# Sine products of the rotary step: all four of a unit on GpSimd, none on VectorE

## What was changed

All four sine products of a unit stand in GpSimd's list, each just ahead of the add that uses it; VectorE's two and its function are gone, and the two semaphores of the sines become one. Shapes, buffers, and the order of all the other steps stay.

```diff
--- before.py
+++ after.py
@@ -317,8 +317,7 @@
         s_sw = sem("halves_swapped")
         s_sq = sem("qk_squared")
         s_cos = sem("qk_times_cos")
-        s_sin = sem("first_swapped_times_sin")
-        s_sin2 = sem("last_swapped_times_sin")
+        s_sin = sem("swapped_times_sin")
         s_rot = sem("qk_rotated")
         s_n2 = sem("norms_squared")
         s_ln = sem("norms_log")
@@ -420,10 +419,10 @@
 
         def vector_steps(s):
             return [
-                ("cos", s, 1, 0), ("sw", s, 1, 1), ("cos", s, 1, 1), ("sin", s, 1), ("sw", s, 2, 0),
+                ("cos", s, 1, 0), ("sw", s, 1, 1), ("cos", s, 1, 1), ("sw", s, 2, 0),
                 ("cos", s, 2, 0), ("sw", s, 2, 1), ("cos", s, 2, 1), ("sw", s, 3, 0), ("cos", s, 3, 0),
                 ("sw", s, 3, 1), ("cos", s, 3, 1), ("rp", s, 0), ("att", s - 1, 3), ("fin", s, 0, 0),
-                ("fin", s, 0, 1), ("fin", s, 1, 0), ("fin", s, 1, 1), ("mid", s - 1), ("md", s, 0), ("sin", s, 3),
+                ("fin", s, 0, 1), ("fin", s, 1, 0), ("fin", s, 1, 1), ("mid", s - 1), ("md", s, 0),
                 ("rp", s, 1), ("md", s, 1), ("fin", s, 2, 0), ("fin", s, 2, 1), ("y", s - 1), ("fin", s, 3, 0),
                 ("fin", s, 3, 1), ("att", s, 0), ("md", s, 2), ("p0", s - 1), ("att", s, 1), ("p12", s - 1),
                 ("md", s, 3), ("res", s - 1), ("sw", s + 1, 0, 0), ("sw", s + 1, 0, 1), ("cos", s + 1, 0, 0),
@@ -431,9 +430,8 @@
 
         def gpsimd_steps(s):
             return [
-                ("add", s - 2, 0), ("add", s - 2, 1), ("sin", s - 2, 2), ("add", s - 2, 2),
-                ("add", s - 2, 3), ("w", s - 1, 0),
-                ("sin", s - 1, 0)]
+                ("add", s - 2, 0), ("sin", s - 2, 1), ("add", s - 2, 1), ("sin", s - 2, 2), ("add", s - 2, 2),
+                ("sin", s - 2, 3), ("add", s - 2, 3), ("w", s - 1, 0), ("sin", s - 1, 0)]
 
         def in_order(steps):
 
@@ -583,7 +581,7 @@
 
                 if l > 1:
                     pool.wait_ge(s_cos, QK_STEPS * PER_LAYER * (l - 1))
-                    pool.wait_ge(s_sin2, STEPS // 2 * PER_LAYER * (l - 1))
+                    pool.wait_ge(s_sin, STEPS * PER_LAYER * (l - 1))
                 for k in (2 * part, 2 * part + 1):
                     one = pool.tensor_tensor(tab_sb[l % 2][:, k, :], tab_raw[:, k, :],
                                              scales[:, k, l:l + 1].to_broadcast([P, LOCAL]), ALU.mult)
@@ -601,7 +599,7 @@
 
             def add(u, i):
                 dst = rot[layer(u) % 2][:, :, step_pairs(i), x_window(u)]
-                pool.wait_ge((s_sin, s_sin2)[i % 2], STEPS // 2 * u + i // 2 + 1)
+                pool.wait_ge(s_sin, STEPS * u + i + 1)
                 pool.wait_ge(s_cos, QK_STEPS * u + 2 * i + 2)
                 pool.tensor_tensor(dst, dst, swapped[i % 2].rearrange("p k (a t) -> p k a t", a=STEP_PAIRS), ALU.add
                                    ).then_inc(s_rot, 1)
@@ -1270,14 +1268,6 @@
                                   tab_sb[l % 2][:, k, t:t + UNIT].unsqueeze(1).to_broadcast([P, STEP_PAIRS, UNIT]), ALU.mult
                                   ).then_inc(s_cos, 1)
 
-            def sines(u, i):
-                t = first_token(u)
-                part = swapped[i % 2].rearrange("p k (a t) -> p k a t", a=STEP_PAIRS)
-                table = tab_sb[layer(u) % 2][:, 2:4, t:t + UNIT]
-                dve.wait_ge(s_sq, QK_STEPS * u + 2 * i + 2)
-                dve.tensor_tensor(part, part, table.unsqueeze(2).to_broadcast([P, 2, STEP_PAIRS, UNIT]), ALU.mult
-                                  ).then_inc(s_sin2, 1)
-
             def split_norms(u, a):
 
                 n = 2 * u + a
@@ -1374,7 +1364,7 @@
             dve.wait_ge(a_state, 1)
             for i in range(2):
                 dve.tensor_copy(max_diag[i], diagonal.unsqueeze(1).to_broadcast([P, HEADS // 2, WINDOW]))
-            does = {"sw": swap, "cos": cosines, "sin": sines, "rp": split_norms, "fin": final, "md": maxima, "att": attended,
+            does = {"sw": swap, "cos": cosines, "rp": split_norms, "fin": final, "md": maxima, "att": attended,
                     "mid": mid, "y": normed, "p0": first_product, "p12": last_products, "res": residual}
             for what, *index in in_order(vector_steps):
                 does[what](*index)
```

## What the kernel has to compute

```python
q = l2norm(q) * qs
k = l2norm(k) * ksc
q = q * cos * scale + rotate_half(q) * sin * scale
k = k * cos * inv + rotate_half(k) * sin * inv
out = local_attention(q, k, v)
```

## Where the time went without the edit

| what | value |
|---|---|
| three runs | 545.65 us (median), 538.69 and 599.41 us |
| the profiled execution, its own time | 545.31 us |
| its span (slowest core) | 543.3 us; the eight cores 535.0 to 543.3 us |
| granted TensorE clock, by core | 0.967 to 0.983 |
| TensorE matmul busy | 497.4 us, 92% of the span |
| VectorE busy | 341.1 us, 63% |
| ScalarE busy | 281.0 us, 52% |
| GpSimd busy | 155.0 us, 29% |
| TensorE's share of the chain that ended last | 77% |
| GpSimd's sines, line 599 | 24 instructions, mean 1714 ns |
| GpSimd's adds, line 606 | 48 instructions, mean 1721 ns |
| VectorE's sines, line 1278 | 24 instructions, 896 to 1517 ns, median 1066 ns |
| swaps, line 1262 | 96 instructions, mean 562 ns |

### Its profile

The page is one execution under the profiler, slowest core; times in us unless marked ns, Lnnn a source line. Parts: engine busy times, 40 slices in busy tenths (PEclk is TensorE's granted clock), DMA queues, the critical chain, the costliest instruction groups (busy, mean ns, idle before and its releaser), DMA issues.

```text
span 543.3 us, 12650 instructions; the slowest of 8 cores (535.0 to 543.3 us)
## 1 busy us (share of the span) xinstructions
PE 497.4 (92%) x4960; PEld 323.9 (60%) x4960; DVE 341.1 (63%) x793; ACT 281.0 (52%) x519; POOL 155.0 (29%) x111
## 2 busy tenths in 40 slices
PE   2779999888999999999999999999999999999985
PEld 0333443445767677576675766756767677676663
DVE  4753460376775767757677587676775767757632
ACT  2124345253555564566645655556555574565631
POOL 0211400162530524406235062241531514306100
PEclk9985699999999999999999999999999999999995
DMA  7472000000010003200032000420004000100000
GB/s 212 72 177 95 1 1 1 1 0 2 12 69 1 2 10 110 78 2 1 2 117 79 2 1 2 118 78 1 2 1 118 1 2 2 40 2 1 2 2 15
DMA packets 22668, 19.54 MB, mean 36 GB/s; under 512 B 10580, under 2 KB 19922, under 8 KB 21842
## 3 DMA queue, kind: packets, MB, share of 16 engines
q1 hardware_dynamic: 22610, 18.74, 12.4%
HBM read 18.54 MB, written 0.20 MB: 34 GB/s over the span
## 4 chain that ended last, share of the span: by engine, by line
PE 77%; ACT 9%; DVE 5%; issue 5%; DMA 2%; POOL 1%; SPq 1%; ACTq 0%; POOLq 0%; DVEq 0%
PE ring L808 11%; PE ring L818 8%; PE ring L881 7%; PE bank L892 6%; PE bank L916 5%; PE ring L905 5%; PE ring L836 4%; PE bank L934 4%; PE bank L828 3%; PE ring L875 3%; PE bank L956 3%; ACT L1118 3%; PE bank L730 2%; PE ring L849 2%; PE ring L713 2%
## 5 line engine op out<-in xcount | busy, mean ns | idle before, releaser
L606 POOL TENSOR_TENSOR arena<-arena 128x720 f32<-128x720 f32 x48 | 82.6, 1721 | 83.7 <-DVE arena L1278 81.8
L599 POOL TENSOR_TENSOR arena<-arena,tab_sb 128x720 f32<-128x720 f32 x24 | 41.1, 1714 | 178.6 <-ACT arena L1046 178.6
L1046 ACT ACTIVATE arena<-arena 128x360 f32<-128x360 f32 x96 | 45.7, 499 | 60.2 <-DVE arena L1262 37.6
L808 PE MATMUL ring<-x_sh,w_qk 128*128 128x180 f32 x384 | 73.6, 329 | 2.5 <-DVE arena L1269 2.5
L808 PEld LDWEIGHTS ring<-x_sh,w_qk 128*128 128x128 f32 x384 | 58.7, 189 | 19.2 <-DVE arena L1269 16.9
L1294 DVE SCALAR_TENSOR_TENSOR arena<-ring,arena 128x360 f32<-128x360 f32 x96 | 47.6, 526 | 25.0 <-PE ring L836 24.5
L818 PE MATMUL ring<-wv_sb,x_sh 128*122 128x512 f32 x96 | 49.6, 619 | 6.4 <-DVE arena L1269 6.4
L1262 DVE STREAM_SHUFFLE arena<-ring 128x360 f32<-128x360 f32 x96 | 54.0, 562 | 0.1
L1302 DVE TENSOR_REDUCE arena<-ring 90x8 bf16<-90x512 f32 x48 | 33.0, 687 | 31.3 <-PE ring L858 31.3
L881 PE MATMUL ring<-arena 64*122 64x90 f32 x768 | 52.3, 276 | 0.0
L1269 DVE TENSOR_TENSOR arena<-ring,tab_sb 128x360 f32<-128x360 f32 x96 | 48.7, 518 | 0.3
(11 more groups left out here) (116 smaller groups left out, 746.6 us busy)
## 6 DMA issues: line engine op xcount, KB each, us to landing
w_qk<-in_L_ffn_Wqk SPq DMA_DIRECT2D x6, 1024.0 KB, 4.9
wv_sb<-in_L_ffn_Wv SPq DMA_DIRECT2D x6, 512.0 KB, 4.6
wo_sb<-in_L_ffn_Wo SPq DMA_DIRECT2D x6, 512.0 KB, 4.5
w_sb<-in_L_ffn_W SPq DMA_DIRECT2D x6, 341.0 KB, 3.0
arena<-early SPq DMA_DIRECT2D x1, 768.0 KB
w_sb<-in_L_ffn_W SPq DMA_DIRECT2D x6, 128.0 KB
tab_raw<-rotary SPq DMA_DIRECT2D x1, 720.0 KB, 13.3
arena<-masks SPq DMA_DIRECT2D x1, 528.0 KB
```

The lines of the kernel that those rows point to most:

```text
L606: pool.tensor_tensor(dst, dst, swapped[i % 2].rearrange("p k (a t) -> p k a t", a=STEP_PAIRS), ALU.add).then_inc(s_rot, 1)
L808: mm = pe.matmul(QK_BANKS[:, k, j * UNIT:(j + 1) * UNIT], w_qk[l % 2][:, k, pair * P:(pair + 1) * P], x_sh[l % 2][:, x_window(u)], start=T ...
```

## Forecast, written ahead of the run

TensorE was taken to bound the six layers (busy 92% of the span); 12 units times 0.67 us, about 8 us, on 545.65 gave 553.7 us, lowered to 552.5 us for the before runs' spread; range 544 to 559 us.

## Measured

New time over old: 1.0092, so slower.

The changed kernel took 549.81 us (median of 20 runs) against 544.60 us for the kernel before in the same rounds. The ratio is 1.0092, 95% interval 1.0048 to 1.0135: slower by about 5 us, clear of the measurement's noise and under 2%. In many executions one or two cores lose some 6 us to a lower granted clock (cores 2 and 6 before, at 0.967), so cores are compared at like clock.

What follows compares the result with a forecast made beforehand.

Steps and rivals of the forecast that it cites:

- The cause: In each unit, GpSimd's add of step 1 ends 1.0 us later and so releases the buffer for step 3's swap later.
- The freed VectorE time gains nothing: On VectorE, sines of 1.30 us and 0.90 us leave each unit; TensorE can't use the first, VectorE waits after the second.
- The delay of the swap: Swap of step 3 starts at about 252.3 instead of 251.63, 0.67 us later in each of 12 units, about 8 us.
- no slack behind the swap: Behind step 3's swap, later adds are done before their users want them, so nothing takes the 0.67 us back.

## Review

### Why the prediction was right in its way and too large in its size

**The cause, right.** The six layers are 12 units of work, two to a layer, each with steps 0 to 3 for its queries and keys. The prediction said that GpSimd's chain of sines and add, now back to back for steps 0 and 1, would release the buffer for the swap of step 3 later than TensorE's projection did. This is the main cause of the 5 us: in units 1 to 11 the swap of step 3, and with it TensorE's matmuls for the values, came 0.5 to 0.6 us later. With step 1's sines alone on GpSimd the kernel took 1.0086 times as long as the kernel before, against 1.0092 for the whole change. With a third buffer for the swapped halves, at the same work on GpSimd, the swap and the values' matmuls started again where they did before (7.64 us into the unit, against 7.63 before and 8.22 changed).

**The freed VectorE time gains nothing, right for this change.** VectorE is busy for 25 us less (341.1 to 316.5 us), but it waits 9.8 us more for TensorE's scores (31.3 to 41.1), and its swaps now wait 16.6 us for GpSimd. In unit 4 the swap of step 2 did start 0.59 us earlier, when the first add ended, as predicted; TensorE's projection of step 3 still started 5.58 us into the unit (5.59 before). Only in unit 0, in which TensorE has no earlier unit's attention to work on, did the runs show something to gain: with a third buffer of swapped halves it took 31.31 us, against 32.12 before the change.

**The delay of the swap, 0.67 us predicted, 0.57 us measured.** GpSimd's starts were counted 1.79 us apart. In unit 4 of the changed kernel an add follows its sines after 1.79 us (240.15 to 241.94), but the sines follow an add after 1.67 us (241.94 to 243.61), so the chain was 0.12 us shorter. The Trainium skill's page "Perfetto Trace Analysis", section "GPSIMD Engine Instruction", advises to time such instructions by the spacing of their starts and not by the reported duration; the trace agrees, as the reported 1.72 us ends 0.05 us after the next start (241.94 + 1.72 against 243.61).

**The step that failed: the prediction saw no slack behind the swap that would take the delay back.** There was slack of 0.2 us in each unit, and it wasn't on the engine that was looked at. ScalarE's copy of the first values stood ready behind a square, so a values' matmul that came 0.59 us later delayed the copy by only 0.38 us. The chain of waits of the kernel before hides this, as it goes there through TensorE. Moving the copy ahead of the square shortened the unit of the kernel before by 0.21 us and that of the changed kernel by 0.00. So a unit lost 0.41 us on average and not 0.67, and the whole made about 5 us, not 8. The forecast of 552.5 us also stood on a base of 545.65 us, the median of three runs, where 20 runs gave 544.60. The range of 544 to 559 us held the measured 549.81, but it was wide: it would have held the kernel before as well.

**Not foreseen, and no cost in this change by chance.** GpSimd finishes its adds earlier, so its scaling of the next layer's tables starts earlier, toward VectorE's first diagonal product, which TensorE awaits. In unit 4 of the changed kernel the product starts at 255.48 us and the scaling ends at 255.55 us, and it takes its usual 0.42 us. With step 3's sines alone on GpSimd the two met for 0.3 us and each unit with such a scaling lost 0.16 us; with all four sines on GpSimd and a third buffer the product took 0.69 to 0.77 us and each lost about 0.3 us. Holding the tables back, with the third buffer in place, until the product was done brought the unit to 34.87 us, that of the kernel before.

**Unit 0 lost more, by the same wait.** Its swap of step 3 was not held up before, so it came 0.89 us later and the unit lost 0.66 us.

**Left open.** Unit 9 of the changed kernel lost 0.68 us, on all cores; with step 1's sines alone on GpSimd it lost 0.34. The difference arises late in the unit, in VectorE's product for the attention's output (line 1310). It starts 0.43 us after the end of the ScalarE instruction it waits for (443.04 against 442.61 us, core 0), and 0.10 us after it in unit 7, and in unit 9 with step 1's sines alone. What held it there isn't shown.

### What to carry to other kernels

Before work is given to an idle engine, follow the buffer that this engine hands back: in a chain with two buffers the added work counts in full once it passes the old releaser, however low the engine's busy share is (29% here), and one more buffer took the wait away. When a delay on a chain is summed, look at each engine that it passes through for a task that is ready but stands in a queue; that slack is subtracted first. And when an engine's later tasks move earlier, ask beside which instruction they now run.

### What the runs showed of the hardware

VectorE's product of two SBUF operands does not slow down in proportion beside GpSimd: it ends a fixed time after GpSimd's instruction. The diagonal product (0.42 us alone) ended 0.28 us after the end of the table scaling both with step 3's sines alone (253.22 + 0.58 against 251.99 + 1.53) and with the third buffer (252.61 + 0.77 against 251.56 + 1.54), although it had started 0.30 us and 0.49 us before that end. In the kernel before, it ended within the row of two scalings (263.50 + 0.60 against 263.04 to 264.75), so there it waited for the first of the two at most. Where it started 0.07 us before the end, it wasn't lengthened (255.48 against 255.55). VectorE's own sines beside an add did the same: 1.30 us, ending at 249.40, 0.77 us after the add's 248.63, where alone they take 0.90 us. With sines of 1.23 to 1.53 us the distance to the add's end was 0.76 or 0.77 us as well. The cosines, with one operand in PSUM and one in SBUF, took 518 ns on average in both kernels, whatever GpSimd did.

The Trainium skill's page "SBUF — State Buffer", section "Who interferes with whom", says that VectorE and GpSimd contend only for a shared port pair, which is an exclusive lock, that a VectorE instruction with two SBUF inputs contends with a GpSimd instruction that reads SBUF, and that one with at most one SBUF input and outside the two-port modes does not. The rows above agree: the products with two SBUF inputs ended 0.28 us and 0.77 us after GpSimd's instruction wherever they met it early enough, and the cosines stayed at 518 ns.
